# GpSimd's two early x sums ahead of its probability work, and V's rounding two slots before V's remainder, in a cross-attention kernel

**Profile.** How to read it: one execution, slowest core, us unless ns; L and a number is a source line. 1 busy time by engine, 2 the same in 40 slices (tenths; PEclk the granted TensorE clock), 3 DMA queues, 4 the chain that set the end, 5 groups by cost and what they waited for, 6 DMA issues and landing times.

```text
span 1507.4 us, 20192 instructions
## 1 busy us (share of the span) xinstructions
PE 1471.2 (98%) x6624; PEld 1196.4 (79%) x6624; DVE 1174.3 (78%) x1373; ACT 907.5 (60%) x1926; POOL 534.1 (35%) x364
## 2 busy tenths in 40 slices
PE   6999999999999999999999999999999999999999
PEld 5666888888888888888787787887878878787887
DVE  6445888787878787878866888888888889888743
ACT  4556655454545454546776777677767767677521
POOL 5344000000000000000223776666766657776640
PEclk9999999999999999999999999999999999999999
DMA  7699756666565656556399888787878777788632
GB/s 279 221 380 392 265 189 213 199 218 208 195 217 187 224 183 223 188 194 201 116 303 321 257 262 258 224 227 227 241 238 255 226 229 234 226 259 247 202 122 84
DMA packets 294952, 344.32 MB, mean 228 GB/s; under 512 B 27456, under 2 KB 168896, under 8 KB 294848
## 3 DMA queue, kind: packets, MB, share of 16 engines
q1 hardware_dynamic: 279616, 328.35, 67.9%
q10 hardware_dynamic: 15232, 14.68, 2.8%
HBM read 196.16 MB, written 143.65 MB: 225 GB/s over the span
## 4 chain that ended last, share of the span: by engine, by line
PE 90%; DVE 3%; issue 2%; ACT 2%; DMA 2%; SPq 1%; POOL 0%; DVEq 0%; ACTq 0%
PE banks L1202 29%; PE banks L1203 28%; PE banks L1204 28%; PE banks L1231 3%; ACT probs L822 1%; SPq L480 1%; DVE c_out L1078 1%; DVE a_ring L983 1%; DMA probs<-s_scratch 1%; DMA c_out<-x 0%; PE banks L1270 0%; DMA out<-c_out 0%; PE banks L1196 0%; ACT v_diag L837 0%; DMA ctx_n<-ctx_x 0%
## 5 line engine op out<-in xcount | busy, mean ns | idle before, releaser
L1202 PE MATMUL banks<-parts,a_ring 128*128 128x512 f32 x1792 | 700.9, 391 | 15.1 <-DVE a_ring L983 15.0
L1204 PE MATMUL banks<-parts,a_ring 128*128 128x512 f32 x1792 | 698.7, 390 | 0.0
L1203 PE MATMUL banks<-parts,a_ring 128*128 128x512 f32 x1792 | 698.6, 390 | 0.0
L1202 PEld LDWEIGHTS banks<-parts,a_ring 128*128 128x128 f32 x1792 | 336.9, 188 | 88.5 <-DVE a_ring L983 18.9
L1204 PEld LDWEIGHTS banks<-parts,a_ring 128*128 128x128 f32 x1792 | 337.1, 188 | 70.6
L1203 PEld LDWEIGHTS banks<-parts,a_ring 128*128 128x128 f32 x1792 | 337.0, 188 | 69.3
L752 ACT CAST a_ring<-a_sum 128x1024 fp32r<-128x1024 f32 x128 | 134.4, 1050 | 228.7 <-PE banks L1204 203.0
L983 DVE TENSOR_TENSOR a_ring<-a_sum,a_ring 128x1024 fp32r<-128x1024 f32 x128 | 212.2, 1658 | 74.3 <-ACT a_ring L752 74.3
L1078 DVE TENSOR_TENSOR c_out<-banks,c_out 128x1024 f32<-128x1024 f32 x158 | 191.9, 1214 | 91.5 <-PE banks L1204 90.8
L822 ACT ACTIVATE probs<-probs,neg_max 128x64 f32<-128x64 f32 x1024 | 258.7, 337 | 5.4 <-DVE neg_max L1092 5.4
L661 POOL TENSOR_TENSOR probs<-probs,row_rec 128x512 f32<-128x512 f32 x128 | 134.9, 1055 | 256.7 <-DVE row_rec L1101 256.7
(11 more groups left out here) (78 smaller groups left out, 1383.9 us busy)
## 6 DMA issues: line engine op xcount, KB each, us to landing
xq<-x_t SPq DMA_DIRECT2D x32, 1024.0 KB, 5.8
s_scratch<-c_out SPq DMA_DIRECT2D x64, 512.0 KB, 3.1
probs<-s_scratch SPq DMA_DIRECT2D x128, 256.0 KB, 4.2
c_out<-x SPq DMA_DIRECT2D x63, 512.0 KB, 5.4
out<-c_out SPq DMA_DIRECT2D x63, 512.0 KB, 4.2
b_raw<-m_scratch SPq DMA_DIRECT2D x29, 1024.0 KB, 6.7
m_scratch<-m_stage SPq DMA_DIRECT2D x16, 1792.0 KB, 13.5
p_scratch<-p_turned SPq DMA_DIRECT2D x448, 64.0 KB, 2.5
```

Of the source, the lines that this page charges most:

```text
L1202: pe.matmul(to, wl, mh, start=first, stop=False, skip_group_check=joined)
L1203: pe.matmul(to, wh, ml, start=False, stop=False, skip_group_check=joined)
L1204: return pe.matmul(to, wh, mh, start=False, stop=last, skip_group_check=joined)
```

**Starting point.**

| what | value |
|---|---|
| median of 3 runs (lowest to highest) | 1510.53 us (1507.29 to 1510.87) |
| profiled execution: time, span | 1509.14 us, 1507.4 us |
| PE busy | 1471.2 us (98%), 6624 matmuls |
| DVE busy | 1174.3 us (78%) |
| ACT busy | 907.5 us (60%) |
| POOL busy | 534.1 us (35%) |
| chain that ended last, by engine | PE 90%, DVE 3%, issue 2%, ACT 2%, DMA 2% |
| mean granted TensorE clock | 0.998 |

**Reference program.**

```python
def _L0_xattn_ref(hidden_states, audio_kv, audio_attention_mask, Wq, Wk, Wv, Wo, ln_gamma, ln_beta, gate):
    # hidden_states (8, 1024, 1024), audio_kv (8, 64, 1024), mask (8, 64) all ones, HEADS 16, HEAD_DIM 64, f32
    a = _layer_norm(audio_kv, ln_gamma, ln_beta)
    Q = (hidden_states @ Wq.T).reshape(B, Tt, HEADS, HEAD_DIM).transpose(0, 2, 1, 3)
    K = (a @ Wk.T).reshape(B, Ta, HEADS, HEAD_DIM).transpose(0, 2, 1, 3)
    V = (a @ Wv.T).reshape(B, Ta, HEADS, HEAD_DIM).transpose(0, 2, 1, 3)
    scores = jnp.einsum('bhtd,bhsd->bhts', Q, K) * HEAD_DIM ** (-0.5)
    attn = jax.nn.softmax(jnp.where(mask, scores, -jnp.inf), axis=-1)
    out = jnp.einsum('bhts,bhsd->bhtd', attn, V).transpose(0, 2, 1, 3).reshape(B, Tt, D)
    return hidden_states + jnp.tanh(gate) * (out @ Wo.T)
```

**Patch.**

`v_split` takes the distance to the first `values` of the half as an argument; ScalarE's rounding of V comes 5 slots ahead instead of 3, VectorE's remainder stays at 3. On GpSimd, in the two slots of step P4, the next half-batch's sums P5 and P6 come before the slot's `split_p_lo` and `normalise` instead of after. GpSimd's second weight remainder waits for the first remainder of the context.

```diff
-        def v_split(z):
-            return [(b, four) for b in range(B) for four in range(2) if values_at(16 * b + 4 * four) // 4 - 3 == z]
+        def v_split(z, ahead):
+            return [(b, four) for b in range(B) for four in range(2) if values_at(16 * b + 4 * four) // 4 - ahead == z]
...
 # GpSimd
             for w in range(ITEMS):
                 hi, lo = w_ring[:, w % 8, 0, :], w_ring[:, w % 8, 1, :]
                 pool.wait_ge(w_hi_made, w + 1)
+                if w == 1:
+                    pool.wait_ge(ctx_lo_made, 1)
                 nc.gpsimd.tensor_tensor(lo, raw_item(w), hi.bitcast(F32), ALU.subtract).then_inc(w_lo_made, 1)
...
                 for z in (2 * s, 2 * s + 1):
+                    if k == P4 and ROUNDS <= n + 1 < 2 * ROUNDS:
+                        sum_a(n + 1, (P5, P6)[z % 2])
                     for u in units(split_slot, z):
                         if u >= ON_PE:
                             split_p_lo(u)
                     for u in units(soft_slot, z - SUM):
                         normalise(u)
-                    if k == P4 and ROUNDS <= n + 1 < 2 * ROUNDS:
-                        sum_a(n + 1, (P5, P6)[z % 2])
...
 # ScalarE
-                    for b, four in v_split(z):
+                    for b, four in v_split(z, 5):
                         split_v_hi(b, four)
...
 # VectorE
-                    for b, four in v_split(z):
+                    for b, four in v_split(z, 3):
                         split_v_lo(b, four)
```

**Predicted.** TensorE, busy for 98% of the span, was taken to head the chain, so only its idle time could be won. 1510.5 - 14 - 0.5 = 1496 us, between 1493 and 1502.

**Outcome.** Faster: a run takes 1.1% less time than it did.

| what | before | after |
|---|---|---|
| median of 4 runs (lowest to highest) | 1510.51 us (1507.29 to 1510.87) | 1492.3 us (1490.9 to 1494.9) |
| ratio to before, 95% interval | | 0.9886, 0.9866 to 0.9906 |
| profiled execution: time, span | 1509.14, 1507.4 us | 1493.38, 1491.6 us |
| PE busy | 1471.2 us (98%) | 1469.6 us (99%) |

A forecast was written before the change was run, and what follows sets the result against it.

The forecast's parts named there:

- nearly all those waits would go: Output stage: TensorE's waits for the left operand's remainder, 7 x 2.1 less a shorter first one, 14 us, would go.
- either half alone would suffice: Output stage: the earlier V rounding or the P5 and P6 sums ahead would each suffice for a 2.1 us wait.
- the V remainders would run beside less of GpSimd's sum for step P3: Output stage: GpSimd reaches the P3 sum some 2 us sooner, so VectorE's V remainders run beside less of it.
- the probability remainders, which GpSimd now makes after its sums, would come in time for the product with V: Output stage: probability remainder at most about 1 to 2 us later; `values`, planned over two slots behind, should have room.
- The feared 1 us in each of 16 half-batches: Strongest way to no gain: TensorE waits in `values` instead, giving back 16 us, ending at 1512 us; within 0.3%: 0.04.
- the start would win 0.5 to 0.7 us from a shorter context remainder: Kernel start: context remainder 0.7 us shorter without GpSimd's second weight remainder beside it; 0.5 us counted in the sum.
- The sum, 14.5 us: Whole kernel: 14 us of output-stage waits and 0.5 us at the start, taken off 1510.5 us.
- the price of a stall: Output stage: each TensorE stall was counted at 2.1 us, the longest wait for the left operand's remainder.

**Where the prediction was right, and which steps of it missed.**

**The cause.** In the output stage each half-batch is a product in seven steps, and TensorE can begin a step only when VectorE has made the remainder of its left operand. Before the change VectorE reached the remainder of step P6 too late about once in each batch, and TensorE ran dry, six times for 2.1 us and once for 1.8 us. In front of that remainder VectorE had lost about 5 us: 2.2 us idle until ScalarE had rounded V, then 3.82 us for two V remainders that take 0.42 us each when GpSimd is quiet. With ScalarE's rounding of V moved two slots earlier alone the kernel took 1492.2 us, with GpSimd's P5 and P6 sums put first alone 1493.0 us, with both 1492.3 us, against 1509.7 to 1510.5 us before. With all of it, TensorE's waits for left-operand remainders fell from 15.0 us to 1.3 us. The two halves don't add up, since there was only one stall for both to end.

How much each half takes away is read from the start of VectorE's addition just before to the end of the P6 remainder, at one place of one batch. That stretch took 14.23 us before, 2.2 us too long: TensorE's last matmul of the step before began at 1028.84 us, so that P6 was due at 1029.07, and it began at 1031.31. The rounding alone made it 11.59 us, the sums alone 12.08 us, both 11.28 us. So the rounding alone left about 0.4 us in hand, the sums alone nothing: TensorE still began P6 0.1 us late there.

**That nearly all those waits would go (14 us of waits): right.** 13.7 us went, and none were left between 900 and 1440 us.

**That either half alone would suffice: right for the rounding, only just for the sums.** The prediction counted both as clearly enough for a 2.1 us wait. By the matmul starts 2.24 us were missing in front of P6, and the sums alone made up 2.15 us.

**That the V remainders would run beside less of GpSimd's sum for step P3: missed for the whole change.** They took 3.48 us together instead of 3.82 us. The P3 sum came about 1.7 us sooner against VectorE's schedule, but the remainders came sooner too, since the rounding held them no longer, and met GpSimd's scaling and the whole P3 sum. Only with the sums moved alone, where VectorE still waited 2.01 us for the rounding, was most of the P3 sum over: 1.67 us. The end came out right because moving the rounding was enough by itself. In the whole change the sums add 0.3 us of margin (11.28 us instead of 11.59 us) and no time that these runs could tell from none.

**That the probability remainders, which GpSimd now makes after its sums, would come in time for the product with V: right, but for one.** TensorE's waits for them, before 2.4 us for GpSimd's and 2.6 us for VectorE's, were 3.0 and 2.3 us, and all of them fell at the start of the output stage. The feared 1 us in each of 16 half-batches, which would have led to 1512 us, did not come. At one place it did: with GpSimd's sums first, alone or in the whole change, one such wait measured 2.16 us, where it was 0.88 us before and 0.55 us with the rounding moved alone.

**That the start would win 0.5 to 0.7 us from a shorter context remainder: right in mechanism and size where it was tested alone, not seen in the whole change.** With only GpSimd's second weight remainder held until the context's first remainder was made, that remainder took 0.69 us instead of 1.52 us and the first score product came 0.7 us earlier. In the profiled execution of the whole change it came at 163.7 us, no earlier than before: TensorE's transposes ahead of it were slower there (busy 3.97 us for 21 instructions between 12 and 16 us, against 2.61 us before and 2.73 us with the hold alone). Why is open.

**The sum, 14.5 us: too small, 15.8 us by the profiled spans and 18.2 us by the medians.** The median, 1492.3 us, so lies 0.7 us below the predicted range of 1493 to 1502 us. The term that was mis-sized is the price of a stall. It was taken from the view of waits, 2.1 us. Matmul starts give 2.34 us: the view counts the idle time from the last matmul's modelled end, and the first one behind a stall is slow. Six stalls less, at 0.26 us each, make that 1.6 us more. Besides, two of the six long stalls were followed by a stretch of half the granted clock at about 1.6 us each, and the profiled execution after the change had one such stretch, behind another wait: 1.6 us more. So 13.7 + 1.6 + 1.6, less 0.6 us of other waits and 0.3 us of a later first score product, is 16.0 us, near the 15.8 us measured.

What is left between 15.8 and 18.2 us is within the spread of single executions, 3.6 us before and 4.0 us after. Part of it may be the clock. Seven other executions of the kernel before, with a median of 1509.7 us, had mean granted clocks of 0.995 to 0.999, on average 0.9974; the four after the change had 0.999, 0.999, 1.000 and 1.000. As an estimate that is 3.9 us lost before and 0.8 us after, 3.1 us apart, where the two profiled executions are 1.6 us apart. These clocks are rounded to 0.001, which is 1.5 us of the span. The rest stays open: the slowest execution after the change, 1494.9 us, had 1.000.

**What to carry to other kernels.**

Find what the queue in front of a late instruction had spent, and compare what each cure takes off it with the length of the stall: one that takes off more ends the stall alone, and a second cure then buys margin, not time. A cure that takes off just as much leaves a small gap that the view of waits may not list, so look at the starts of the matmuls. When two dependent instructions sit in the same slot of two engines' queues, put the first a slot or two ahead, so that the second engine doesn't sit idle with its whole queue behind it. Price a stall of TensorE by the starts of its matmuls around it and by the granted clock behind it, not by the wait alone.

**What the runs showed of the hardware.**

VectorE and GpSimd took turns, operation by operation, in the rows read here where both had two operands in SBUF, the memory on the chip where the kernel keeps its tiles. Before the change, in the timeline:

```profile
1018.13 1.05 POOL L661 TENSOR_TENSOR probs<-probs,row_rec 128x512 f32<-128x512 f32 x1
1018.17 2.09 DVE L983 TENSOR_TENSOR a_ring<-a_sum,a_ring 128x1024 fp32r<-128x1024 f32 x1
```

VectorE's 1.22 us operation began beside GpSimd's scaling, which ended at 1019.18, and ended at 1020.26: it ran only afterwards. GpSimd's next sum, which began at 1019.13, then took 3.39 us where it takes 2.40 us alone. VectorE's addition at 1017.03, whose first operand is in PSUM, where TensorE's products stand, took its usual 1.23 us beside a GpSimd remainder that took its usual 1.30 us. The Trainium skill, SBUF — State Buffer, "SBUF: two separate sides", says that the port pair shared by VectorE and GpSimd is an exclusive lock held for the whole instruction, which a VectorE operation with two SBUF inputs takes against a GpSimd operation that reads SBUF; the trace agrees, with these numbers. A V remainder of 0.42 us could so take up to 2.39 us: a short operation pays for the whole of a long one.

A stall of 2 us was at times followed by a stretch of 3.4 us in which TensorE's granted clock stood at half. Over the five profiled executions (before, the whole change, and each of its three parts alone) TensorE waited for 1.9 us or more 16 times behind the first stage: six times each before the change and with the hold on GpSimd's weight remainder alone, twice after the change, once each with the rounding alone and with the sums alone. Five of these waits were followed by such a stretch, within 1.4 us of the restart: two before the change, one with the hold alone, one after the change, none with the rounding alone and one with the sums alone. Up to the last product no such stretch came there without such a wait. Why some of these waits bring one and others don't, the runs don't show. With the hold alone and with the sums alone it read as follows (one fence each; columns: length, then busy us and instructions of PE, PEld, DVE, ACT, POOL; granted clock; DMA share; GB/s). Each pair of windows holds one stretch, so its share of half clock is spread over both:

```profile
1209.00:1212.50 3.50, 2.94 (x9) 2.35 (x10) 3.46 (x6) 2.44 (x9) 1.48 (x2) 0.75 0.25 94
1212.50:1216.00 3.50, 3.50 (x13) 2.78 (x13) 3.50 (x4) 0.59 (x1) 3.50 (x2) 0.76 0.71 181
```

```profile
840.00:843.50 3.50, 1.45 (x4) 1.16 (x4) 2.73 (x5) 0.00 (x0) 3.50 (x3) 0.78 0.73 195
843.50:850.00 6.50, 6.50 (x26) 5.33 (x25) 3.75 (x6) 4.77 (x13) 5.38 (x4) 0.86 1.05 364
```

The Trainium skill, TensorE: Matmul & The Clock Gate, "What's actually happening", says that a gate passes TensorE's clock in full or by half, depending on how busy the engine has lately been; the matmul pitch of 0.43 us against 0.23 us fits the two levels.
